# A decoder layer on eight cores: new tables of turns for the same steps

### What does this kernel compute?

```python
def attn(x, w_qkv, b_qkv, w_out, b_out):              # 16 heads of 16
    q, k, v = to_heads(split(x @ w_qkv + b_qkv, 3))
    scores = where(j >= i, q @ k.T / sqrt(16), -inf)
    return merge(softmax(scores) @ v) @ w_out + b_out
def xattn(q, k, v, W_proj, b_proj):                   # |i - j| <= 64
    scores = where(abs(i - j) > 64, -inf, heads(q) @ heads(k).T / sqrt(16))
    return merge(softmax(scores) @ heads(v)) @ W_proj.T + b_proj
def ffn(x, gate_w, Wu, Wv, Wo):                       # E = 8, R = 64
    topv, topi = top_k(x @ gate_w, 2);  w = softmax(topv)
    Y = (silu(x @ Wu) * (x @ Wv)) @ Wo                # one per expert
    return sum(Y[topi] * w)
x = layernorm(x + attn(x, w_qkv, b_qkv, w_out, b_out))
x = layernorm(x + xattn(x, ctx_1024, ctx_1024, W_proj, b_proj))
x = layernorm(x + ffn(x, gate_w, Wu, Wv, Wo))
```

### What was edited?

The five tables have other turns, so each engine issues its steps in another order; nearly every step of the pipeline has moved by some places against the others. No step is added or taken away, but one wait of the step gate_tanh is gone. In the opening, x and the QKV weights are loaded ahead of the context, whose splitting goes behind that of Q and K; the expert weights are loaded sooner, the residual rows, the output weights and the context's values later; the value bias and the second expert weight split go behind the first maxima. At the end, the expert output of batch 13 moves from behind the last cross projection to ahead of it.

```diff
 SYNC_PLAN = {
-    ("load_ctxT",): (0, 17, 178, 285, 620, 820, 1086, 1358),
-    ("load_xT",): (1, 15, 56, 121, 293, 414, 487, 857),
-    ("load_qkv_weights",): (2,),
-    ("load_ctx",): (9, 57, 124, 134, 629, 853, 1158, 1429),
-    ("load_x",): (11, 59, 290, 405, 648, 924, 1195, 1493),
-    ("load_constants", 1): (22,),
-    ("load_constants", 3): (30,),
-    ("stack_qk",): (48, 53, 77, 96, 207, 235, 299, 353, 502, 558, 753, 824, 1096, 1134, 1368, 1405),
-    ("load_constants", 2): (63,),
+    ("load_xT",): (0, 7, 37, 105, 276, 434, 658, 952),
+    ("load_qkv_weights",): (1,),
+    ("load_ctxT",): (2, 54, 122, 430, 785, 918, 1242, 1521),
+    ("load_constants", 3): (8,),
+    ("stack_qk",): (26, 39, 70, 83, 187, 215, 287, 350, 497, 560, 726, 789, 1014, 1097, 1375, 1406),
+    ("load_x",): (43, 181, 270, 394, 663, 1119, 1163, 1492),
+    ("load_constants", 1): (45,),
+    ("load_ctx",): (108, 341, 436, 450, 718, 968, 1244, 1496),
+    ("load_constants", 2): (157,),
...
 TENSOR_PLAN = {
-    ("project_qk", 0): (13, 18, 42, 46, 88, 98, 202, 216, 354, 396, 535, 548, 874, 908, 1152, 1181),
-    ("project_qk", 1): (16, 21, 45, 47, 95, 100, 212, 228, 372, 415, 538, 555, 881, 959, 1159, 1232),
-    ("project_v",): (36, 41, 80, 154, 173, 298, 323, 337, 447, 764, 1033, 1056, 1306, 1329, 1473, 1599),
-    ("value_bias",): (50,),
-    ("scores", 0, 0): (65, 91, 127, 157, 275, 326, 436, 523, 659, 810, 966, 1092, 1239, 1364, 1517, 1642),
-    ("att_transpose", 1): (495, 628, 687, 800, 939, 1114, 1212, 1386, 1479, 1605, 1756, 1863, 1980, 2033, 2111, 2135),
-    ("project", 1): (528, 708, 722, 889, 1021, 1164, 1294, 1427, 1554, 1678, 1795, 1885, 1991, 2052, 2120, 2139),
-    ("transpose_x2",): (572, 763, 814, 930, 1055, 1203, 1328, 1467, 1593, 1709, 1824, 1927, 2010, 2083, 2138, 2161),
-    ("expert_in", 0): (600, 792, 832, 978, 1101, 1251, 1373, 1491, 1619, 1736, 1852, 1950, 2027, 2124, 2148, 2173),
-    ("expert_in", 1): (643, 816, 858, 994, 1142, 1267, 1413, 1530, 1657, 1748, 1869, 1967, 2038, 2131, 2154, 2180),
-    ("expert_out",): (678, 864, 918, 1038, 1191, 1311, 1446, 1571, 1692, 1799, 1910, 2004, 2074, 2163, 2189, 2198),
+    ("project_qk", 0): (9, 13, 40, 53, 63, 100, 179, 226, 352, 366, 541, 558, 820, 839, 1072, 1091),
+    ("project_qk", 1): (11, 15, 41, 56, 87, 109, 209, 230, 355, 392, 553, 581, 829, 864, 1080, 1103),
+    ("project_v",): (31, 35, 82, 147, 161, 277, 309, 332, 419, 724, 970, 996, 1225, 1248, 1444, 1600),
+    ("scores", 0, 0): (58, 79, 119, 150, 258, 325, 429, 524, 620, 801, 914, 1053, 1165, 1300, 1454, 1606),
+    ("value_bias",): (75,),
+    ("att_transpose", 1): (504, 618, 687, 898, 928, 1195, 1267, 1400, 1507, 1624, 1745, 1839, 1935, 2056, 2101, 2139),
+    ("project", 1): (518, 664, 707, 921, 943, 1204, 1308, 1420, 1543, 1665, 1792, 1890, 1987, 2065, 2124, 2144),
+    ("transpose_x2",): (580, 714, 844, 977, 1090, 1246, 1353, 1464, 1591, 1705, 1831, 1928, 2017, 2084, 2143, 2162),
+    ("expert_in", 0): (611, 748, 877, 1029, 1139, 1268, 1377, 1497, 1626, 1737, 1856, 1949, 2036, 2102, 2151, 2174),
+    ("expert_in", 1): (638, 755, 903, 1062, 1183, 1289, 1403, 1525, 1641, 1773, 1870, 1968, 2048, 2112, 2163, 2182),
+    ("expert_out",): (679, 795, 949, 1114, 1232, 1325, 1448, 1563, 1685, 1811, 1906, 2001, 2079, 2135, 2190, 2198),
...
 SCALAR_PLAN = {
-    ("ctx_head",): (3, 149, 218, 573, 772, 1050, 1323, 1612),
-    ("xT_upper",): (6, 33, 71, 166, 327, 446, 780, 1068),
-    ("ctx_middle",): (7, 159, 231, 591, 789, 1064, 1337, 1622),
-    ("qk_head",): (19, 24, 58, 66, 111, 119, 248, 279, 379, 421, 542, 612, 888, 971, 1162, 1244),
-    ("qk_middle",): (27, 37, 62, 79, 117, 137, 265, 297, 411, 454, 564, 642, 916, 986, 1189, 1259),
-    ("values2",): (28, 31, 81, 85, 480, 601, 662, 750, 914, 1094, 1187, 1366, 1459, 1585, 1716, 1831),
+    ("xT_upper",): (3, 19, 47, 155, 308, 522, 762, 1007),
+    ("qk_head",): (14, 21, 44, 59, 106, 118, 233, 256, 362, 401, 561, 615, 843, 879, 1088, 1152),
+    ("qk_middle",): (20, 32, 52, 73, 114, 165, 251, 275, 381, 421, 604, 642, 871, 939, 1138, 1237),
+    ("ctx_head",): (23, 90, 182, 578, 876, 1117, 1351, 1632),
+    ("ctx_middle",): (28, 110, 331, 699, 907, 1128, 1395, 1738),
+    ("values2",): (192, 282, 407, 446, 610, 622, 925, 935, 1143, 1230, 1274, 1408, 1634, 1648, 1905, 1926),
...
 VECTOR_PLAN = {
-    ("ctx_rest",): (5, 155, 225, 581, 778, 1057, 1330, 1618),
-    ("split_qkv_weights", 0): (10,),
-    ("split_qkv_weights", 1): (14,),
-    ("split_qkv_weights", 2): (20,),
-    ("qk_rest", 0): (23, 32, 60, 72, 114, 125, 253, 286, 399, 429, 551, 633, 892, 982, 1167, 1255),
-    ("qk_rest", 1): (25, 34, 61, 75, 116, 129, 256, 291, 403, 438, 556, 636, 906, 983, 1179, 1256),
-    ("set_marks", 0): (26,),
-    ("set_marks", 1): (35,),
-    ("set_marks", 2): (44,),
-    ("set_marks", 3): (49,),
-    ("add_value_bias",): (51,),
-    ("split_expert_weights", 0): (54,),
-    ("split_expert_weights", 1): (55,),
+    ("split_qkv_weights", 0): (6,),
+    ("split_qkv_weights", 1): (10,),
+    ("split_qkv_weights", 2): (12,),
+    ("qk_rest", 0): (16, 27, 46, 62, 111, 137, 238, 264, 372, 408, 568, 625, 849, 884, 1102, 1161),
+    ("qk_rest", 1): (17, 29, 48, 69, 112, 141, 245, 267, 377, 413, 599, 628, 857, 891, 1108, 1178),
+    ("set_marks", 0): (18,),
+    ("ctx_rest",): (25, 102, 220, 587, 881, 1123, 1364, 1637),
+    ("set_marks", 1): (30,),
+    ("set_marks", 2): (38,),
+    ("set_marks", 3): (42,),
+    ("split_expert_weights", 0): (51,),
+    ("split_expert_weights", 1): (78,),
+    ("add_value_bias",): (92,),
...
 GPSIMD_PLAN = {
-    ("xT_lower",): (8, 38, 74, 176, 338, 481, 788, 1118),
-    ("split_ctx",): (12, 168, 240, 604, 804, 1070, 1342, 1627),
-    ("split_qk",): (29, 40, 64, 83, 118, 144, 283, 307, 417, 473, 571, 646, 922, 993, 1196, 1266),
-    ("x_bias",): (52, 90, 320, 431, 677, 954, 1227, 1525),
-    ("x1_bias",): (233, 300, 357, 408, 545, 738, 887, 981, 1139, 1254, 1410, 1519, 1668, 1774, 1880, 1969),
+    ("xT_lower",): (5, 24, 50, 162, 336, 525, 802, 1036),
+    ("split_qk",): (22, 33, 55, 77, 115, 172, 254, 280, 385, 479, 643, 653, 880, 953, 1155, 1241),
+    ("split_ctx",): (36, 113, 348, 706, 910, 1234, 1510, 1762),
+    ("x_bias",): (96, 249, 314, 424, 827, 1184, 1313, 1535),
+    ("x1_bias",): (241, 294, 369, 621, 821, 895, 956, 1025, 1371, 1414, 1589, 1635, 1778, 1917, 1958, 2045),
...
                 elif step == "gate_tanh":
                     act.wait_ge(gate_step, GATE_STEPS * k + 3)
-                    wait(act, gate_step, GATE_STEPS * k - 1)
                     for j in range(2):
```

More of the change, by code:

```diff
@@ L65 @@
-    ("store",): (710, 885, 1001, 1127, 1274, 1398, 1486, 1613, 1730, 1859, 1948, 2041, 2115, 2182, 2201, 2207),
+    ("load_constants", 3): (8,),
+    ("stack_qk",): (26, 39, 70, 83, 187, 215, 287, 350, 497, 560, 726, 789, 1014, 1097, 1375, 1406),
+    ("load_x",): (43, 181, 270, 394, 663, 1119, 1163, 1492),
+    ("load_constants", 1): (45,),
+    ("stack_ctx",): (57, 127, 533, 824, 1069, 1301, 1545, 1788),
+    ("stack_max1",): (104, 120, 178, 244, 345, 426, 590, 656, 822, 965, 1093, 1247, 1330, 1502, 1647, 1757),
@@ L66 @@
+    ("load_ctx",): (108, 341, 436, 450, 718, 968, 1244, 1496),
+    ("load_constants", 2): (157,),
+    ("stack_x1",): (247, 315, 396, 472, 592, 756, 922, 1038, 1122, 1269, 1441, 1568, 1687, 1818, 1908, 1978),
+    ("stack_max2",): (378, 467, 526, 713, 782, 999, 1065, 1167, 1298, 1462, 1597, 1726, 1855, 1943, 2012, 2082),
+    ("store",): (950, 973, 1172, 1329, 1458, 1504, 1706, 1812, 1841, 1927, 1964, 2051, 2140, 2184, 2201, 2207),
 }
 TENSOR_PLAN = {
-    ("project_qk", 0): (13, 18, 42, 46, 88, 98, 202, 216, 354, 396, 535, 548, 874, 908, 1152, 1181),
@@ L69 @@
-    ("project_qk", 1): (16, 21, 45, 47, 95, 100, 212, 228, 372, 415, 538, 555, 881, 959, 1159, 1232),
-    ("project_v",): (36, 41, 80, 154, 173, 298, 323, 337, 447, 764, 1033, 1056, 1306, 1329, 1473, 1599),
-    ("value_bias",): (50,),
-    ("scores", 0, 0): (65, 91, 127, 157, 275, 326, 436, 523, 659, 810, 966, 1092, 1239, 1364, 1517, 1642),
-    ("fine_mask", 0, 0): (67, 92, 130, 160, 277, 329, 439, 525, 661, 813, 970, 1100, 1243, 1372, 1518, 1644),
-    ("scores", 0, 1): (68, 93, 132, 165, 280, 331, 440, 531, 670, 827, 972, 1115, 1245, 1387, 1521, 1647),
@@ L75 @@
[L75 to L109, removed]
@@ new lines @@
+    ("project_v",): (31, 35, 82, 147, 161, 277, 309, 332, 419, 724, 970, 996, 1225, 1248, 1444, 1600),
+    ("scores", 0, 0): (58, 79, 119, 150, 258, 325, 429, 524, 620, 801, 914, 1053, 1165, 1300, 1454, 1606),
+    ("fine_mask", 0, 0): (60, 84, 121, 152, 271, 329, 433, 527, 634, 805, 932, 1059, 1171, 1302, 1459, 1616),
+    ("scores", 0, 1): (61, 80, 126, 166, 261, 328, 439, 536, 627, 809, 930, 1071, 1181, 1317, 1460, 1611),
+    ("fine_mask", 0, 1): (65, 85, 128, 171, 272, 330, 442, 540, 635, 815, 940, 1078, 1191, 1323, 1469, 1620),
@@ new lines @@
+    ("scores", 0, 2): (66, 91, 133, 190, 296, 344, 494, 594, 783, 874, 1023, 1126, 1257, 1370, 1554, 1696),
```

(111 more changed lines are left out.)

90 lines of the change are left out of this document (24 added, 66 removed), and 2 rows, old and new, of the table SCALAR_PLAN.

### Where does the old version spend its time?

The page is one execution under the profiler, slowest core; times in us unless marked ns, Lnnn a source line. Parts: engine busy times, 40 slices in busy tenths (PEclk is TensorE's granted clock), DMA queues, the critical chain, the costliest instruction groups (busy, mean ns, idle before and its releaser), DMA issues.

```text
span 374.1 us, 10476 instructions; the slowest of 8 cores (365.4 to 374.1 us)
## 1 busy us (share of the span) xinstructions
PE 338.0 (90%) x3716; PEld 266.1 (71%) x3716; DVE 269.1 (72%) x617; ACT 192.4 (51%) x457; POOL 236.2 (63%) x455
## 2 busy tenths in 40 slices
...
GB/s 180 206 236 192 141 158 175 149 204 125 119 56 174 161 44 159 141 103 71 83 116 190 70 60 117 183 116 37 109 24 38 88 59 59 30 29 3 16 17 28
DMA packets 48541, 39.89 MB, mean 107 GB/s; under 512 B 6889, under 2 KB 45929, under 8 KB 48489
## 3 DMA queue, kind: packets, MB, share of 16 engines
...
## 4 chain that ended last, share of the span: by engine, by line
PE 63%; SPq 13%; DVE 7%; issue 6%; DMA 5%; POOL 4%; ACT 2%; POOLq 0%; ACTq 0%; DVEq 0%
PE bank_l L688 11%; PE bank_s L577 7%; PE bank_t L609 7%; PE bank_o L623 6%; SPq L460 6%; PE bank_l L707 5%; SPq L468 5%; PE bank_l L543 5%; PE bank_s L588 4%; PE bank_s L651 3%; PE bank_l L556 3%; PE bank_o L632 2%; PE bank_l L651 2%; PE bank_x L639 2%; DMA stack_ctx<-part_ctx 2%
## 5 line engine op out<-in xcount | busy, mean ns | idle before, releaser
L903 DVE TENSOR_REDUCE negmax<-bank_s 128x4 f32<-128x512 f32 x128 | 85.3, 681 | 25.1 <-PE bank_s L588 24.3
L821 ACT ACTIVATE probs<-bank_t 128x512 f32<-128x512 f32 x128 | 73.0, 600 | 22.4 <-PE bank_t L609 18.9
L1088 POOL TENSOR_SCALAR_AFFINE_SELECT probs<-probs 128x512 f32<-128x512 f32 x64 | 40.8, 652 | 14.6 <-ACT probs L821 14.2
L623 PE MATMUL bank_o<-probs,val 128*32 128x128 f32 x1024 | 43.1, 282 | 0.0
L543 PE MATMUL bank_l<-xT_hl,wqkv_hl 128*128 128x256 f32 x192 | 32.9, 324 | 9.3 <-DVE wqkv_hl L882 9.3
L543 PEld LDWEIGHTS bank_l<-xT_hl,wqkv_hl 128*128 128x128 f32 x192 | 28.7, 224 | 10.9 <-issue 10.4
L577 PE MATMUL bank_s<-stack_k,stack_q 99*128 99x128 bf16 x256 | 28.2, 239 | 6.4 <-DMA stack_k<-part_k 4.0
L1093 POOL TENSOR_SCALAR_AFFINE_SELECT probs<-probs 128x256 f32<-128x256 f32 x64 | 28.5, 445 | 8.5 <-ACT probs L821 8.3
L707 PE MATMUL bank_l<-wo_sb,hid 128*128 128x256 f32 x128 | 31.2, 386 | 0.8 <-ACT hid L870 0.7
L1112 POOL TENSOR_TENSOR rstd<-vareps,mhalf 128x1 f32<-128x1 f32 x48 | 27.3, 569 | 4.1
L1109 POOL TENSOR_SCALAR vareps<-meanvar 128x1 f32<-128x1 f32 x48 | 10.6, 221 | 29.7 <-DVE meanvar L943 29.7
...
## 6 DMA issues: line engine op xcount, KB each, us to landing
...
```

The costliest lines, as they stand in the source:

```text
L623: mm = pe.matmul(bank_o[VW * a:VW * a + VW, u * P:(u + 1) * P], val[:, k % 4, HPU * u + a, :], probs[:, u, a, :], start=True, stop=True, t ...
L821: act.activation(probs[:, u].rearrange("p a n -> p (a n)"), bank_t[u % 2][:], ACT.Exp, scale=SCALE).then_inc(exped[i], 1)
L903: dve.tensor_reduce(negmax[i][:, HPU * u:HPU * (u + 1)], bank_s[u % 2][:].rearrange("p (a n) -> p a n", a=HPU), AX_X, ALU.max, negate=True ...
L1088: pool.affine_select(out=pr, in_=pr, compare_op=ALU.is_ge, fill=0.0, base=0, pattern=[[0, HPU], [-1, P]], channel_multiplier=1).then_inc(m ...
```

### What were the times without the change?

| | before |
|---|---|
| median of 3 runs | 374.73 us (374.42 to 375.06) |
| profiled execution, device time | 375.85 us |
| its span, slowest core | 374.1 us (cores 365.4 to 374.1) |
| granted TensorE clock, mean by core | 0.945 to 0.966 |
| TensorE matmul busy | 338.0 us, 90% |
| VectorE busy | 269.1 us, 72% |
| GpSimd busy | 236.2 us, 63% |
| ScalarE busy | 192.4 us, 51% |

### What was expected?

TensorE was taken as nearly always busy from about 110 to 320 us, leaving gains where it starves. The opening's 1.2 us start and 1.2 us VectorE gain summed to 2.4 us off: 372.3 us, range 367.5 to 377.0.

### Faster or slower?

The edit saved 4.2% of the run time.

The kernel after takes 359.1 us (median of 4 runs, 357.07 to 361.52) against 374.89 us for the kernel before beside it: ratio 0.9584, 95% interval 0.9546 to 0.9622. It is 15.8 us faster, outside the predicted range of 367.5 to 377.0. The profiled execution took 357.07 us; its cores span 350.8 to 355.3 us and their mean granted clock is 0.955 to 0.972.

A forecast was written before the change was run, and what follows sets the result against it.

The forecast's parts named there:

- earlier start: Opening: weights issued about 0.45 us sooner, their first split about 0.8 us shorter; first matmul and scores some 1.2 us earlier.
- freed VectorE: Opening: third projection's remainder goes ahead of both expert weight splits, freeing up to 2.44 us, half counted: 1.2 us.
- The step that failed: About 110 to 320 us: TensorE nearly always busy at full clock, so a new order should cost or save little.
- the split: Opening, VectorE: second expert weight split, no longer ahead of the third projection's remainder; up to 2.44 us, counted as 1.2.
- The end: Batch 13's second expert product moves ahead of batch 15's last projection, leaving less to fill the tail; counted as zero.
- The removed wait: The wait taken from gate_tanh is implied by the one before it; counted as nothing.
- strongest counter-case: New order opens a gap; ten more microseconds at clock 0.50 cost up to 5 us, giving about 377.3 us.
- The reading that TensorE is about three quarters busy before 50 us: After the first matmul at 9.28, up to about 50 us, TensorE starves at clock 0.50 to 0.67, so time can be won.

### Why the prediction had the direction and missed the size

The prediction forecast 372.3 us, by an earlier start and a freed VectorE in the opening; the kernel took 359.1. These two steps make 1 to 2.2 of the 15.8 us that were won, so that the direction came out right owes little to the mechanism forecast: most of the gain has a cause that the prediction had put at little or nothing.

- **The step that failed: that from about 110 to 320 us, where TensorE is nearly always busy, a new order of the same matmuls should cost or save little.** TensorE was busy 30.00 of 30 us there, but its busy time holds the changes between full-width matmuls and matmuls on 32-column tiles. Four scores matmuls take 0.226 us ahead of a full-width step and 0.319 ahead of a tiled one; a mask takes 0.066 us ahead of a tiled step and 0.172 ahead of a full-width one. The new order puts masks next to other masks and to the weighing, and has 114 tiled runs instead of 166. That is the main cause: with the masks from about 113 us on put back directly behind their scores (45 more runs, nothing else changed) the kernel took 365.9 us instead of 359.1. The busy time of TensorE at equal clock (time at half clock counted half, mean of the cores) went from 311.6 to 321.5 us, against 321.4 before the change, and the time from the first expert tanh to the twelfth from 184.5 to 192.2 us, against 192.9. The Trainium skill, TensorEngine Tiling (Array Packing), section Tiling Modes, states the drain at a change of mode; the prediction did not draw on it.
- **The earlier start was right.** 1.2 us were forecast; the first matmul came 1.4 us earlier, with the weights issued 0.48 us sooner and the first split 0.69 us long instead of 1.52. The first scores, forecast to gain the same 1.2 us, came 2.3 us earlier (29.6 to 27.3 us, mean of the cores).
- **The freed VectorE moved as forecast, and by more, but is worth little.** The third projection's remainder was served 5.4 us earlier, where the start and the split together were given at most 3.6. With this and the earlier start undone the kernel lost 1 to 1.6 us by its times and 2.2 in the mean span of the cores; 2.4 were forecast. The intervals of the two kernels overlap, so the runs do not tell these sizes apart, and neither step is the main gain.
- **The end was counted as nothing and was not.** From the twelfth expert tanh to the last the kernel takes 39.9 us after and 42.6 before. It stays at 40.1 to 40.2 us with the late masks put back, with the opening undone, and with the opening and all masks undone, so other moves bring these 2.7 us; which ones stays open, as the move of batch 13's expert product was not tried alone. The removed wait is implied by the one before it in the code and was not tried alone either. In the last 24 us TensorE works 16.96 us after and 17.60 before.
- **The clock.** The prediction's strongest counter-case, a new gap that keeps the clock at 0.50, did not come: from 30 to 40 us the granted clock is 0.66 after and 0.50 before, from 40 to 50 it is 0.68 and 0.67. A gain by the clock had no term in the sum. Busy time at half clock fell by 9.7 us (29.2 to 19.5, mean of the cores), an estimated 4.8 us of time. No run isolates it; it was 17.5 us with the late masks put back and 16.7 with the opening undone, so neither accounts for it. Part of it can be chance: a kernel with the old opening, and only masks moved behind it, had 24.1 us. The reading that TensorE is about three quarters busy before 50 us holds from 30 us on; from 10 to 30 us it was busy 5.85 and 6.04 of each 10 us.
- **A limit of the cause.** Fewer tiled runs alone do not help. In the kernel before, delaying fourteen masks in the middle to join other tiled steps (152 runs instead of 166) left the time at 374.5 against 374.0 us: the moves saved 1.85 us at their own places, but three transposes of the row maxima then waited 0.28 to 0.36 us for the maximum over a delayed mask, and a few steps on all but 0.1 us was lost. The new tables group many more masks for the same waiting: from 120 to 310 us TensorE is idle 1.4 us with them and 0.5 with the late masks put back, 45 more runs, while the fourteen masks alone raised it from 1.8 to 2.7.
- **What stays open.** With the opening and all masks undone (171 runs) the kernel took 370.5 us; the last 3.5 us up to 374.0, or an estimated 4.4 as the kernel before had five runs fewer, come from other moves, which tell mainly ahead of the first expert tanh and behind the twelfth.
